# TensorE order in a four-layer attention kernel: five of nine tile pairs go back to multiplying the values ahead of the second tile's scores

**Trace summary.** One profiled execution on the slowest core, in us unless ns is written; L12 is line 12 of the kernel. 1 busy time (PEld: TensorE's weight loads), 2 busy tenths in 40 slices (PEclk: granted clock), 3 DMA queues, 4 the chain that ended last, 5 costly groups with the idle time before them and its releaser, 6 DMA issues. The chain is left out here.

```text
span 6373.8 us, 114209 instructions
## 1 busy us (share of the span) xinstructions
PE 5795.1 (91%) x42813; PEld 2938.2 (46%) x42813; DVE 3977.4 (62%) x9254; ACT 3974.7 (62%) x5736; POOL 2267.5 (36%) x2662
## 2 busy tenths in 40 slices
PE   0289999999999999999999999999999999998699
PEld 0134444444444444444444444444444444444466
DVE  7556666666666666666666666666666666663344
ACT  0067777767767777677777677777677767775110
POOL 2313343444433343343444433433343344432100
PEclk9899999999999999999999999999999999998766
DMA  3533333334343322333343333332243333330110
GB/s 116 122 59 56 66 74 68 75 74 81 68 88 73 60 60 59 62 81 68 75 88 74 73 69 75 66 63 62 57 85 68 74 75 74 71 61 8 44 31 24
DMA packets 251876, 434.41 MB, mean 68 GB/s; under 512 B 80093, under 2 KB 125093, under 8 KB 251221
## 3 DMA queue, kind: packets, MB, share of 16 engines
q1 hardware_dynamic: 248277, 421.07, 32.2%
q0 software_dynamic: 3072, 6.30, 0.3%
HBM read 285.95 MB, written 139.02 MB: 67 GB/s over the span
## 5 line engine op out<-in xcount | busy, mean ns | idle before, releaser
L999 ACT ACTIVATE la_prob<-la_score 120x720 f32<-120x720 f32 x4608 | 3280.2, 770 | 1133.9 <-PE la_score L693 1127.9
L1123 DVE TENSOR_REDUCE la_neg_max<-la_job 120x1 f32<-120x360 f32 (+1 forms) x4608 | 2218.7, 525 | 1162.6 <-PE la_job L693 1129.5
L693 PE MATMUL la_out<-la_prob,la_v_aug 120*32 120x360 f32 (+1 forms) x18432 | 1725.9, 481 | 0.2
L693 PE MATMUL la_job<-la_k_stack,la_q_stack 48*120 48x360 f32 x4608 | 946.5, 384 | 24.2 <-DVE la_neg_max L1123 23.1
L693 PE MATMUL la_score<-la_c_stack,la_d_stack 48*120 48x360 f32 x4608 | 690.8, 363 | 137.8 <-DMA la_d_stack<-parts_scratch 86.3
L693 PEld LDWEIGHTS la_job<-la_k_stack,la_q_stack 48*120 48x120 f32 x4608 | 470.8, 180 | 747.6 <-issue 683.9
L693 PE MATMUL la_score<-la_q_stack,la_k_stack 50*120 50x360 f32 x4608 | 714.3, 366 | 46.2 <-ACT la_prob L999 43.9
L693 PEld LDWEIGHTS la_out<-la_prob,la_v_aug 120*32 120x32 f32 (+1 forms) x18432 | 456.5, 110 | 627.5 <-issue 595.3
L1319 POOL TENSOR_TENSOR la_part<-la_opT,la_part 96x360 fp32r<-96x360 f32 x384 | 358.0, 961 | 735.2 <-DVE la_part L1065 614.1
L693 PEld LDWEIGHTS la_score<-la_c_stack,la_d_stack 48*120 48x120 f32 x4608 | 388.5, 181 | 401.1 <-issue 261.6
L1336 POOL TENSOR_TENSOR la_c_norm<-la_c_norm,la_minus_half 120x24 f32<-120x24 f32 x96 | 398.2, 4171 | 395.2 <-DVE la_c_norm L1035 395.2
(11 more groups left out here) (172 smaller groups left out, 5785.8 us busy)
## 6 DMA issues: line engine op xcount, KB each, us to landing
parts_scratch<-la_part SPq DMA_DIRECT2D x192, 540.0 KB, 5.5
la_q_stack<-parts_scratch SPq DMA_DIRECT2D x576, 90.0 KB, 3.3
la_k_stack<-parts_scratch SPq DMA_DIRECT2D x576, 90.0 KB, 4.1
la_c_stack<-parts_scratch SPq DMA_DIRECT2D x576, 90.0 KB, 4.3
la_d_stack<-parts_scratch SPq DMA_DIRECT2D x576, 90.0 KB, 5.1
la_resid<-state_scratch SPq DMA_DIRECT2D x32, 540.0 KB, 8.7
state_scratch<-la_x SPq DMA_DIRECT2D x32, 540.0 KB, 9.4
la_c_tok<-state_scratch SPq DMA_DIRECT2D x64, 180.0 KB, 4.5
```

What stands on the lines that cost most here:

```text
L693: return nc.tensor.matmul(out, a, b, start=start, stop=stop)
L999: nc.scalar.activation(prob[:, at % 3, 2 * pair:2 * pair + 2, :], score_ps[0:P, 2 * pair:2 * pair + 2, 0:HALF], ACT.Exp, scale=-1.0 if at ...
L1123: nc.vector.tensor_reduce(neg_max[:, g, half, col:col + 1], keys, AX.XY, ALU.max, negate=True).then_inc(bank_free[bank], 1)
```

**Old kernel.**

| | before |
|---|---|
| median of 3 runs | 6366.31 us (6357.06 to 6375.58) |
| the profiled execution, its time | 6375.58 us |
| its span in the trace | 6373.8 us |
| PE (TensorE matmul) busy | 5795.1 us, 91% |
| PEld (weight load) busy | 2938.2 us, 46% |
| DVE (VectorE) busy | 3977.4 us, 62% |
| ACT (ScalarE) busy | 3974.7 us, 62% |
| POOL (GpSimd) busy | 2267.5 us, 36% |
| DMA queues | 434.41 MB, mean 68 GB/s |
| mean granted TensorE clock | 0.958 |

**Reference program.**

```python
for i in range(L):                       # 4 layers, 12 heads of 16
    q, k, v, c = (heads(x @ W[i] + b[i]) for W, b in ...)
    cn = jnp.linalg.norm(c, axis=-1, keepdims=True)
    s1 = 1.0 - jnp.einsum('bhld,bhrd->bhlr', c, c) / (cn * jnp.swapaxes(cn, -1, -2)) + eye
    p1 = jax.nn.softmax(s1, axis=-1)
    s2 = jnp.einsum('bhld,bhrd->bhlr', q, k) * scale
    p2 = jax.nn.softmax(s2, axis=-1)
    ctx = jnp.einsum('bhlr,bhrd->bhld', 0.5 * p1 + 0.5 * p2, v)
    attn_out = layer_norm(ctx @ Wo[i] + bo[i] + x, g1[i], b1[i])
    h = jax.nn.gelu(attn_out @ Wi[i] + bi[i], approximate=False)
    x = layer_norm(h @ Wo2[i] + bo2[i] + attn_out, g2[i], b2[i])
```

**Change tried.**

`FREE_AT` loses the slots 38, 44, 50, 62 and 68. At those pairs TensorE does `values` of both earlier slots, then `maxima`, then the second tile's scores. ScalarE's order depends on `FREE_AT` only at slots divisible by 6, which stay as they were.

```diff
-FREE_AT = (38, 44, 50, 60, 62, 64, 66, 68, 70)
+FREE_AT = (60, 64, 66, 70)
```

**Outcome.** The edit cost 0.67% of the run time.

The changed kernel takes 6406.83 us against 6366.31 us (medians of five runs each), ratio 1.0067 over all runs with a 95% interval of 1.0048 to 1.0087: slower, about 40 us, and above the forecast range. The profiled execution after was a quick one among its kind (6386.95 us, span 6385.2 us), so its trace shows where the time goes but not the whole size. In it the 30 steps from the second step's first scores to the last step's took 5234.7 us against 5204.3 before, +30.4 us. The stretch behind the last attention scores took 504.2 us against 528.1, at a granted clock of 0.72 against 0.68; one trace of each kernel does not show whether that belongs to the change.

The account below looks back on a forecast made before the run. TensorE was taken to carry the time, with no work added or removed; +0.3 - 0.4 + 0.2 = +0.1 us a step, times 31 steps, +3 us, gave 6369 us, with 6350 to 6389 us 8 times in 10.

Parts of the forecast that it names:

- What a moved pair costs: Slots 38 and 50: a pair in the new order costs about 0.2 us more at 50, an estimated 0.3 at 38.
- Slot 44's gain: Slot 44: moved la_out matmuls fill about 0.6 of the 0.76 us wait for VectorE's bank, net about -0.4 us a step.
- Slots 62 and 68 absorbed by the wait for d_stack: Slots 62 and 68: each loses 0.3 to 0.5 us, absorbed by the 2.8 us wait at the step's start.
- The rival that put the time at 6400 us by letting the reload slip: Slots 62 and 68: reload moves back too, nothing absorbed, 31 x (0.1 + 1.0) us, 6400 us; slower in all 0.15.
- the sum: Whole step: +0.3 - 0.4 + 0.2 = +0.1 us, times 31 steps +3 us, no measurable change.

**Why the prediction was wrong.**

The kernel was forecast at 6369 us, unchanged, and measured 6406.83 us, ratio 1.0067 (1.0048 to 1.0087). The main cause: at slots 38 and 50 of every step a second group of value matmuls now stands ahead of the second tile's scores, and these start 0.6 us later (at slot 38 2.80 us behind the pair's first scores instead of 2.19). ScalarE runs dry: it is idle 1.23 us ahead of slot 39's exponentials, 0.62 us in the old order, and the scores of the next pair need the PSUM banks that those exponentials free. The old order, TensorE (slots 38 and 39) and then ScalarE:

```profile
3351.07 0.42 PE L693 MATMUL la_score<-la_q_stack,la_k_stack 50*120 50x360 f32 x2
...
3353.26 0.49 PE L693 MATMUL la_score<-la_q_stack,la_k_stack 50*120 50x360 f32 x4
```

```profile
3353.64 1.43 ACT L999 ACTIVATE la_prob<-la_score 120x720 f32<-120x720 f32 x2 [0.62 <-PE la_score L693]
```

With only these two slots moved the kernel took 6390.24 us against 6359.52 us beside it (1.0031 to 1.0066): +31 us of the 40, and the trace gives 0.61 + 0.47 = 1.08 us a step, 33 us over 31 steps.

Point by point:

- **What a moved pair costs (the step that failed).** The forecast compared slot 50 (old order, 3.53 us) with slot 54 (new order, 3.51 us and a wait of 0.22 us behind it) and booked 3.73 us, +0.2. It said that ScalarE ended both, although the pair after slot 50 opened without a wait: there TensorE set the length. And it took the idle time in the bracket of the row for the whole cost of that wait. Start to start the opening of the next pair tells more. In the old order four score matmuls lead to the maxima in 0.48 us; behind the two waits it takes 0.92 us. These are the rows of slot 40, before and after the change:

```profile
3354.90 0.64 PE L693 MATMUL la_score<-la_q_stack,la_k_stack 50*120 50x360 f32 x4
3355.38 0.34 PE L693 MATMUL la_job<-la_k_stack,la_q_stack 48*120 48x360 f32 x2
```

```profile
3380.95 0.43 PE L693 MATMUL la_score<-la_q_stack,la_k_stack 50*120 50x360 f32 x2 [0.23 <-ACT la_prob L999]
3381.61 0.43 PE L693 MATMUL la_score<-la_q_stack,la_k_stack 50*120 50x360 f32 x2 [0.23 <-ACT la_prob L999]
3381.87 0.33 PE L693 MATMUL la_job<-la_k_stack,la_q_stack 48*120 48x360 f32 x2
```

  So the next pair is longer by 0.44 to 0.50 us, not by 0.22, and slots 38 and 50 cost 0.61 and 0.47 us instead of 0.3 and 0.2; at 38 another 0.16 us lies in the pair itself. The rows overlap, and that hides the rest: four score matmuls in a row lead to the next in 0.43 to 0.48 us, so two in about half of that, while the row of two alone lasts 0.43 us, and the bracket counts from its end. The Trainium skill says of such rows (Perfetto Trace Analysis, the part on the Tensor Engine Instruction) that the time the profile gives for a matmul is "a model, not a measurement", since its end is estimated. This case is in keeping with that: the second bracket of 0.23 us, counted from such an end, stands where 0.44 us were lost from start to start.

- **Slot 44's gain (failed too, by the same error).** It was booked at -0.4 us net: VectorE's bank is waited for 0.76 us once a step, and the moved matmuls were to cover 0.6 of it. That half held, the wait fell to 0.15 us and the pair from 4.50 to 4.05 us. But the pair behind it then opened late like the others, 4.91 to 5.36 us; 0.6 less 0.4 leaves room for 0.2 us of that. Moved alone, slot 44 changed nothing (ratio 0.9974 to 1.0010).

- **Slots 62 and 68 absorbed by the wait for d_stack (right).** They lost 0.64 us together (0.6 to 1.0 was forecast), and the step's first scores waited that much less for the reloaded d_stack; slots 56 to the next step's first stayed at 33.7 us in the changed kernel. With only these two moved the kernel was not slower, ratio 0.9984 (0.9962 to 1.0007). The rival that put the time at 6400 us by letting the reload slip named a time near the measured one by a mechanism that does not act.

- **What the sum did not hold: the granted clock.** A step's long wait for d_stack is often followed by a stretch at the lower level of the clock, and its first pair then takes 5.3 us or more instead of 3.97; with 62 and 68 moved, and the wait shorter, that was rarer (25 of 30 steps before, 16 after, 14 with the two moved alone). Against this stands a new low stretch at slot 46, 6 of 30 steps, 1.5 us each. With slot 44 left in the old order and the other four moved the kernel took 6372.34 us at a median clock of 0.965, ratio 1.0029 (1.0008 to 1.0050), while all five moved gave 6406.83 us at 0.960, ratio 1.0067. Over 26 runs of the kernel before, 0.001 of mean granted clock went with 5.4 us, so by an estimate 0.005 is worth 27 us, about the 24 us between the two ratios. The Trainium skill tells of a kernel (TensorE: Matmul & The Clock Gate, on HAM oscillation in real kernels) in which the wait for a DMA throttled the engine again each time. Here the low level followed the d_stack wait in most steps, 25 of 30 before, and not in all. At slot 46 no DMA is waited for: the gaps are three of about 0.2 us, with the engine busy between them; what in them makes the clock fall in one step and not in the next was not isolated.

The sum by what was measured, in us a step: +0.61 (38), 0.0 (44), +0.47 (50), 0.0 (62 and 68 with the wait they shorten) is +1.08, times 31 is +33 us. The remaining 7 us are less than the intervals resolve. The clock's two effects lie in them, of opposite sign and of some 10 to 30 us each by the medians; neither is shown clear of noise.

**What to carry to other kernels.**

When two engines hand tiles to and fro through a fixed set of banks, price a reordering from start to start over two periods: the producer's delay comes back at the opening of the next one, and the idle time in a row's bracket can be half of it. Work that feeds the other engine goes ahead of work that nobody waits for. A wait that ends on a fixed chain elsewhere (here the reload of d_stack) absorbs what is lost between the chain's start and its end, and nothing that is lost ahead of its start.

**What the runs showed of the hardware.**

- Idle time moved out of one long wait into short ones came with a higher granted clock: with slots 62 and 68 moved the wait for d_stack fell from 76.5 to 42.0 us, and the median granted clock was 0.9645 instead of 0.960. The time went from 6359.52 to 6342.04 us, but its interval (0.9962 to 1.0007) holds no change. Over 26 runs of the kernel before, 0.001 more of mean granted clock went with 5.4 us less time; most of the spread between its runs (6334 to 6396 us) goes with it.
- The clock also fell where no wait was longer than 0.24 us (slot 46, granted 0.68 in a stretch of 3.5 us, 1.00 just ahead of it).
- At slot 39 scores issued straight behind la_out matmuls reached ScalarE later than scores behind maxima: from the first score's start to the exponential's 0.48 us (3364.26 to 3364.74) against 0.37 us (3379.75 to 3380.12). What sets this delay was not isolated.
